# A graph layer's edge stage: fixed banks and addresses on TensorE, tile scores copied side by side by ScalarE

## The chip, the cores and the metric

The kernel runs on one core of a Trainium2 chip. A core has TensorE (PE in the profile, its weight loads PEld), VectorE (DVE), ScalarE (ACT), GpSimd (POOL) and SyncE (SP), each with an instruction queue of its own, and sixteen DMA engines. The metric is the time of one execution on the device, in microseconds; smaller is better. The comparison is made with the median of several runs.

## The reference

One layer of a graph network: attention over edges plus linear attention, then a mixture of experts. Only the edge part matters here. There are 6250 nodes of 512 features, 100000 edges sorted by target (`dst`), 8 heads of 64:

```python
xn = _layernorm(x, axis=-1)
feat_v = (feat @ W_val + b_val).reshape(N, HEADS, OUT_FEATS)
el = jnp.einsum('nhf,hf->nh', feat_src, attn_l)
er = jnp.einsum('nhf,hf->nh', feat_dst, attn_r)
e = el[src] + er[dst]
e = jnp.where(e >= 0, e, NEG_SLOPE * e)
exp_e = jnp.exp(e - e_max[dst])
denom = jax.ops.segment_sum(exp_e, dst, num_segments=N)
a = exp_e / jnp.maximum(denom[dst], 1e-16)
msg = feat_v[src] * a[:, :, None]
rst = jax.ops.segment_sum(msg, dst, num_segments=N)
```

## The kernel before

The kernel first makes tables (set-up), projects all nodes, does the linear attention, then the edge stage, and last the join and the experts. The nodes are 49 tiles of 128 (`NT`). The sorted edges are cut into 832 steps of up to 128 edges (`ST`), none of which spans two tiles; 16 steps (`U`) are a chunk, so 52 chunks (`NCH`). The first tiles hold over a hundred steps each, the last ones about eight, since the targets are spread unevenly. A step that is the last one of its tile "turns"; there are 48 turns between tiles.

For each step a gather (POOL, `indirect_dma_start`, L641) brings 128 rows of 520 floats (512 values and 8 source scores) of `v_table` into one of 32 slots of `vg` (two chunks). DVE makes a one-hot matrix `hot` of the targets (L1189, four steps at a time) and weights the rows (L1183, `step_pv`). PE multiplies `hot` by the rows in two halves of 260 columns, fp32, and adds them to the sums of the current tile in PSUM (L1569, `step_mm`): four matmul records a step.

Beside the steps of chunk c the scores of chunk c+1 are made, hand-placed between the steps: PE multiplies the transposed one-hot by the target scores of the tile, 24 columns of `er_flat` (`expanded`, one product a step, by `product` L1388, two after each of the steps in `BETWEEN`, for chunk c+2); DVE sums them and adds the source scores that the gathers brought (`scored`, L1129 to L1132: it waits for all 16 gathers of chunk c+1); PE transposes (`turned_e`, L1538, after step 1); DVE takes running maxima (`run_max`, `linked`, `joined_max`, after its steps 7, 9, 11), helped by small products of PE (after steps 3, 5) and by an exponential of ACT (`factor`); PE transposes back (`turned_max`, L1550, after step 8); DVE subtracts (`shifted`, L1165, after step 13) and ACT takes the exponential (`weights`, L768). Between two chunks PE closes the sums, DVE multiplies them by a factor per target (`rescaled`, `acc_kept`), and PE loads them again through the identity (L1589).

Which tile a step belongs to is known only at run time. A word per chunk (`chunk_tab`) holds the first tile and 16 bits, one for each step that turns. PE, in the kernel before, reads the words of three chunks, works out a bit, the tile and the pair of banks of every step, and an address in `er_flat` for each score product. At a turn it closes the old pair (two empty matmuls, L1558), waits, and opens the other pair; the two pairs alternate. ACT copies a pair of banks to `fin` after every step (`snapshot`, L774): for a step that does not turn it copies a dummy pair, and it does so only once PE is one step further; the places come from `room_tab`. SP stores each finished tile to `agg`.

POOL may gather into the slots of steps i and i+1 (i even) once both steps of the chunk two earlier are done:

```python
if later(c, 2) and i % 2 == 0:
    apart(pool, s("step_mm"), c * U + (i + 2 - 2 * U))
```

Of the kernel before, what the change touches and what calls it, by code (L numbers as in the profile page):

```python
# [17 lines left out]
P = 128  # L18
# [7 lines left out]
U = 16  # L26
# [22 lines left out]
PREP, DUMMY = 4, 5  # L49
BETWEEN = (2, 4, 6, 7, 9, 10, 11, 12)  # L50
# [10 lines left out]
    "e_xt", "e_ymm", "ends_in", "ends_out", "er_mm", "er_split", "ev_tp", "experts_in", "fac_in", "fl_mm",  # L61
    "fold_mm", "fold_out", "fold_v", "g_in", "g_mm", "g_out", "g_zero", "hot_t", "jn_den", "jn_m", "jn_x",
    "lg_mm", "lg_tp", "lg_xt", "lk_done", "lk_mm", "local_out", "m_in", "m_tp", "mx_b", "mx_mm", "mx_n1",
    "mx_n2", "mx_norm", "mx_out", "mx_q0", "mx_q1", "mx_q2", "mx_q3", "mx_qn", "mx_st0", "mx_st1", "mx_st2",
    "mx_st3", "p_exp", "p_row", "p_set", "pj_kexp", "pj_kf", "pj_kmin", "pj_ks", "pj_kv", "pj_q", "pj_qf",
    "pj_st0", "pj_st1", "pj_tp", "pj_tt", "pj_v", "pj_vout", "pj_x0", "pj_x1", "pj_x2", "pj_x3", "pj_xhi",
    "pj_xn", "pj_xt", "prep_link", "pw_hi", "pw_lo", "qf_st0", "qf_st1", "r_exp", "r_sum", "r_zeroed",
    "rb_mm", "rescaled", "rows_in0", "rows_in1", "rt_exp", "rt_link", "rt_mask", "rt_pos", "rt_rank",
    "rt_sub", "sc_mm", "sc_out", "sel_in", "sel_mm", "setup_in", "st_agg", "st_eps", "st_inv", "st_seen",
    "start_mm", "step_idx", "step_mm", "step_pv", "tab_begun", "tab_cols", "tab_mm", "tab_rows", "tables_in",  # L70
    "tabs_ready", "tabs_ready2", "tok_put", "v_set", "w_hi", "w_lo", "weights_in", "wo_in", "xn_st0",
    "xn_st1", "xn_st2", "xn_st3", "y_slots")
# [62 lines left out]
def turn_of(eng, bits, i):  # L135

    return eng.snap((bits >> (i + FIRST.bit_length() - 1)) & 1, min_val=0, max_val=1)


def room_of(eng, d):  # L140

    return eng.snap((d & 1) * (2 * D), min_val=0, max_val=2 * D)


def next_tile(eng, d, turn):

    return eng.snap((d + turn).with_bounds(min_val=0, max_val=NT - 1))
# [18 lines left out]
def gps_layer(nc, x, src_rows, dst_rows, dst_last, w_src, b_src, w_dst, b_dst, w_val, b_val, attn_l,  # L166
# [15 lines left out]
    with ExitStack() as ctx:  # L182
# [269 lines left out]
        def _(sp):  # L452
# [62 lines left out]
            for d in range(NT):  # L515
                tile_store(d, d % 2)
# [340 lines left out]
        def _(dve):  # L857
# [338 lines left out]
            def chunk(c, b, r, own):  # L1196
                more = not (isinstance(c, int) and c == NCH - 1)
                n, q = 1 - b, (r if b == 0 else r + 1)
                for i in range(U):
# [5 lines left out]
                    if i == 3 and later(c, 1):  # L1205
                        factored(c)
                        rescaled(c, room_of(dve, own[0][0]))
# [543 lines left out]
```

## Time and profile before

| what | value |
|---|---|
| median of 3 runs | 3460.86 us (3452.41 to 3469.01) |
| the profiled execution | 3474.82 us |
| its span, first to last instruction | 3473.0 us |
| PE busy in it | 2444.0 us, 70% |
| DVE busy | 1819.4 us, 52% |
| POOL busy | 1310.7 us, 38% |
| ACT busy | 912.0 us, 26% |
| mean granted clock of PE | 0.835 |

How to read it: a group of instructions has its line, engine, operation, what it writes and reads, its count, its busy time and the mean of one, and behind the bar the idle time of the engine just before them with what ended it. "issue" is time in which the engine waited for nothing that the profile shows. In a timeline each row begins with start and length in microseconds; the bracket is the idle time before it. Engine names with a q are sequencers or DMA queues.

### The profile page before, as it was taken

To read this page: it belongs to the slowest core of one execution; us is meant where nothing else is said; L and a number is where in the kernel's file an instruction comes from. 1 tells how busy PE (TensorE), PEld (TensorE's weight loads), DVE (VectorE), ACT (ScalarE), POOL (GpSimd) and SP (SyncE) were. 2 spreads that over 40 slices of the span, in tenths; PEclk is the share of its full clock that TensorE was granted. 3 is DMA by queue.
4 is the path that set the end of the run, shared out by engine and by line. 5 is a ranking of instruction groups with operands and counts; after the bars stand their busy time and mean duration, and the time that the engine had idled before them with its cause. 6 is when DMAs were issued, how large, how long until landed. Compare 5 with 4: busy or idle time off the path is not lost. (4 is left out here: it accounts for less than half of the span.)

```text
span 3473.0 us, 52870 instructions
## 1 busy us (share of the span) xinstructions
PE 2444.0 (70%) x11245; PEld 1778.4 (51%) x11246; DVE 1819.4 (52%) x3905; ACT 912.0 (26%) x1917; POOL 1310.7 (38%) x1406
## 2 busy tenths in 40 slices
PE   4999998566877777777777878788233329999400
PEld 3777775223555555555555555555233328888300
DVE  5444444686656565655656655555353334444333
ACT  0111111011333333333333323333443313333100
POOL 0100001202555555555555555552143342222244
PEclk8999998898888898898988888988555559999755
DMA  3122223654555555555655555553656634444576
GB/s 115 57 68 68 68 68 94 204 167 137 161 156 162 150 167 164 159 156 165 176 163 168 164 159 177 169 157 102 227 131 139 129 78 137 146 145 146 175 243 231
DMA packets 238266, 507.93 MB, mean 146 GB/s; under 512 B 50320, under 2 KB 76432, under 8 KB 238208
## 3 DMA queue, kind: packets, MB, share of 16 engines
q0 software_dynamic: 85936, 274.85, 28.0%
q1 hardware_dynamic: 134752, 196.94, 18.4%
q10 hardware_dynamic: 17520, 35.44, 3.1%
q8 instruction: 28, 0.46, 0.1%
q14 instruction: 30, 0.25, 0.0%
HBM read 394.73 MB, written 112.37 MB: 146 GB/s over the span
## 5 line engine op out<-in xcount | busy, mean ns | idle before, releaser
L641 POOL DMA_INDIRECT arena<-v_table,idx x832 | 883.1, 1061 | 889.9 <-PE ps L1569 668.1
L1569 PE MATMUL ps<-arena 128*128 128x260 f32 x3328 | 1045.8, 453 | 94.5 <-issue 69.3
L774 ACT ACTIVATE arena<-ps x832 | 501.8, 603 | 1071.7 <-PE ps L1569 812.4
L1569 PEld LDWEIGHTS ps<-arena 128*128 128x128 f32 x3328 | 656.9, 216 | 239.0 <-issue 145.0
L1388 PE MATMUL ps<-arena 128*128 (+4 forms) x1994 | 472.1, 333 | 174.8 <-issue 72.8
L1183 DVE TENSOR_TENSOR arena<-arena 128x512 f32<-128x512 f32 x832 | 537.6, 687 | 0.0
L1388 PEld LDWEIGHTS ps<-arena 128*128 128x128 f32 (+1 forms) x1994 | 302.3, 193 | 401.3 <-issue 281.1
L1393 PE MATMUL ps<-ident,arena 128*128 128x128 f32 x1128 | 213.9, 308 | 304.8 <-DVE arena L1261 246.0
L1393 PEld LDWEIGHTS ps<-ident,arena 128*128 128x128 f32 x1128 | 150.9, 159 | 326.3 <-DVE arena L1261 250.9
L681 POOL DMA_INDIRECT arena<-xn_table,e_idx x105 | 98.9, 942 | 282.8 <-PE ps L1393 262.6
L618 POOL TENSOR_SCALAR ag<-ag 128x1 f32<-128x1 f32 x49 | 10.7, 219 | 490.5 <-DVE ag L1000 490.4
L1340 DVE TENSOR_TENSOR xt_lo<-ps,xt_hi 128x512 fp32r<-128x512 f32 x105 | 72.6, 692 | 212.8 <-ACT xt_hi L841 183.6
L692 POOL DMA_INDIRECT arena<-y_table,slot_of x98 | 100.6, 1026 | 131.5 <-DVE arena L1379 79.0
L1172 DVE TENSOR_SCALAR r_all<-ps 128x8 f32<-128x8 f32 x51 | 8.5, 167 | 256.4 <-PE ps L1388 224.7
L1189 DVE TENSOR_TENSOR arena<-col_no,arena 128x512 f32<-128x512 f32 x208 | 141.8, 682 | 1.3
L818 ACT ACTIVATE arena<-arena,r_den 128x64 f32<-128x64 f32 x392 | 98.6, 334 | 155.6 <-DVE r_den L1246 155.5
L1388 PE MATMUL ps<-w_hi,xt_hi 128*128 x420 | 129.2, 308 | 2.6 <-issue 1.6
L1589 PE MATMUL ps<-arena,ident 128*128 128x260 f32 x204 | 66.1, 452 | 82.4 <-DVE arena L1180 49.8
L1243 DVE TENSOR_SCALAR r_den<-arena 128x8 f32<-128x8 f32 x49 | 8.6, 176 | 219.0 <-DMA arena<-agg 218.8
L1388 PE MATMUL ps<-w_hi,xt_lo 128*128 x420 | 119.4, 284 | 0.0
L1388 PE MATMUL ps<-w_lo,xt_hi 128*128 x420 | 118.4, 282 | 0.0
L1183 DVE TENSOR_TENSOR arena<-ps,r_all 128x512 f32<-128x512 f32 x51 | 35.3, 692 | 152.9 <-PE ps L1558 104.7
(269 smaller groups left out, 3535.5 us busy)
## 6 DMA issues: line engine op xcount, KB each, us to landing
y_table<-arena SPq DMA_DIRECT2D x105, 256.0 KB
arena<-local_table ACTq DMA_DIRECT2D x52, 512.0 KB
arena<-in_x SPq DMA_DIRECT2D x98, 256.0 KB
arena<-v_table,idx POOLq DMA_INDIRECT x832
v_table<-arena SPq DMA_DIRECT2D x49, 260.0 KB, 2.9
agg<-arena SPq DMA_DIRECT2D x49, 260.0 KB
arena<-agg SPq DMA_DIRECT2D x49, 260.0 KB
x_mix<-arena SPq DMA_DIRECT2D x49, 256.0 KB
```

Source lines behind the costliest of these rows:

```text
L641: pool.indirect_dma_start(vg[:, j % 2 * U + i, :], None, v_table, bass.IndirectOffsetOnAxis(ap=idx[:, j, i:i + 1], axis=0))\
L681: pool.indirect_dma_start(xg[:, j % 4, :], None, xn_table, bass.IndirectOffsetOnAxis(ap=e_idx[:, j:j + 1], axis=0)).then_inc(s(f"eg_in{j % ...
L692: pool.indirect_dma_start(cy[:, j * TOP + k, :], None, y_table, bass.IndirectOffsetOnAxis(ap=slot_of[:, t, k:k + 1], axis=0)).then_inc(s(f ...
L774: act.activation(halves(fin[:, bass.ds(room, DH)], HALF), halves(ps[:, bass.ds(room, 2 * D)], D)[:, :, 0:HALF], ACT.Copy).then_inc(s("act_ ...
L818: last = act.activation(da[:, j, cols], da[:, j, cols], ACT.Copy, scale=r_den[:, j, h:h + 1])
L1183: return dve.tensor_tensor(out_[:, :, 0:D // 2].rearrange("p i (h f) -> p i h f", h=H // 2), in_[:, :, 0:D // 2].rearrange("p i (h f) -> p ...
L1189: dve.tensor_tensor(hot[:, i // V], col_no[:].unsqueeze(1).broadcast_to([P, V, P]), dst_local[:, bass.ds(t, V)].unsqueeze(2).broadcast_to( ...
L1340: dve.tensor_tensor(xt_lo[:, slot, :], bank[slot], xt_hi[:, slot, :].bitcast(F32), ALU.subtract)\
L1388: last = pe.matmul(dst, a, b, start=(opened and i == 0), stop=(closed and i == n - 1))
L1393: last = pe.transpose(dst[:, c * P:(c + 1) * P], src[:, c * P:(c + 1) * P], ident[:])
L1569: last = pe.matmul(ps[:, bass.ds(acc + h * D, HALF)], hot[:, i // V, i % V, :], vg[:, b * U + i, h * HALF:(h + 1) * HALF], start=False, st ...
L1589: pe.matmul(ps[:, bass.ds(base + h * D, HALF)], ident[:], acc_kept[:, h, :], start=True, stop=False)
```

## The change

PE uses one fixed pair of banks (2 and 3) for the sums of every tile. At a turn it reads a register from a new table (`stored_tab`), waits until the tile before is stored, closes the pair and counts that (`tile_sum`), waits for ACT's snapshot of that very step, and opens the same pair again. Its waits for the weighted rows are made for two steps at once. It keeps one test and branch a step, now on a bit of one word.

ACT works out the tiles instead: before each snapshot it copies the 24 target scores of one step of chunk c+2 side by side into `er_cur`, from which PE's score products read at fixed addresses, in four groups of four: after steps 6, 10, 14 and at the chunk's end. A snapshot waits for the number of closings (`tile_sum`) instead of PE's step count. DVE no longer reads the words; five row operations of the set-up go (those for `odd`), and `fin` holds one tile. Cut to its core:

```diff
-PREP, DUMMY = 4, 5
-BETWEEN = (2, 4, 6, 7, 9, 10, 11, 12)
+DUMMY, ACC, PREP = 0, 2, 4
+BETWEEN = (6, 10, 14)
...
+            def tile_scores(i, d, word):
+                last = act.activation(er_cur[:, i * 3 * H:(i + 1) * 3 * H], er_flat[:, bass.ds(d * (3 * H), 3 * H)], ACT.Copy)
+                if i % V == V - 1:
+                    last.then_inc(s("er_set"), 1)
+                return next_tile(d, turn_of(word, i)) if i < U - 1 else d
+
-            def snapshot(t, room):
+            def snapshot(t, room, closings):
                 if later(t, 1):
                     act.wait_ge(*past("act_step", t))
-                act.wait_ge(s("step_mm"), t + 2)
+                act.wait_ge(s("tile_sum"), closings)
                 act.activation(halves(fin[:, bass.ds(room, DH)], HALF), halves(ps[:, bass.ds(room, 2 * D)], D)[:, :, 0:HALF],
                                ACT.Copy).then_inc(s("act_step"), 1)
 
             def chunk(c, b, r, own):
                 more = not (isinstance(c, int) and c == NCH - 1)
-                rooms = looked_up(ENGINE.Activation, room_tab, c * U, U, DUMMY * D)
+                ahead = not (isinstance(c, int) and c >= NCH - 2)
+                (d, word), (d2, word2) = own[0], own[-1]
+                if ahead:
+                    act.wait_ge(s("er_mm"), c + 2)
                 for i in range(U):
-                    snapshot(c * U + i, rooms[i])
+                    if ahead:
+                        d2 = tile_scores(i, d2, word2)
+                    turn = turn_of(word, i) if more or i < U - 1 else 1
+                    closings = (d + turn).with_bounds(min_val=0, max_val=NT)
+                    snapshot(c * U + i, turn * (2 * D), closings + 1)
+                    d = closings.with_bounds(min_val=0, max_val=NT - 1)
                     if not more:
                         continue
-                    if i == 4:
+                    if i == 5:
                         factor(c + 1)
-                    elif i == 7:
+                    elif i == 8:
                         weights(c + 1, 1 - b)
...
-            step_of(dve.tensor_scalar(odd, d_r, 0.5, -0.25, ALU.mult, ALU.add))
-            step_of(dve.tensor_scalar(odd, odd, ROUND, -ROUND, ALU.add, ALU.add))
-            step_of(dve.scalar_tensor_tensor(odd, odd, -2.0, d_r, ALU.mult, ALU.add))
-            step_of(dve.tensor_scalar(odd, odd, float(2 * D), -float(DUMMY * D), ALU.mult, ALU.add))
-            step_of(dve.tensor_tensor(odd, odd, turn, ALU.mult))
-            step_of(dve.tensor_scalar(room_tab[0:1, :], odd, float(DUMMY * D), None, ALU.add))
+            dve.tensor_scalar(stored_tab[0:1, :], d_r, 16.0, float(past("fin_st", 0)[1]), ALU.mult, ALU.add)
...
-            def expanded(c, first, n, d, bits):
-                if first == 0:
+            def expanded(c, g):
+                if g == 0:
                     pe.wait_ge(s("hot_t"), c + 1)
                     wait_past(pe, s("e_lin"), c, 1)
-                for i in range(first, first + n):
-                    last = product(spread[:, i * 3 * H:(i + 1) * 3 * H],
-                                   [(hot_t[:, i * P:(i + 1) * P], er_flat[:, bass.ds(d * (3 * H), 3 * H)])])
-                    if i < U - 1:
-                        d = next_tile(pe, d, turn_of(pe, bits, i))
+                pe.wait_ge(s("er_set"), c * (U // V) + (g + 1))
+                for i in range(g * V, g * V + V):
+                    cols = slice(i * 3 * H, (i + 1) * 3 * H)
+                    last = product(spread[:, cols], [(hot_t[:, i * P:(i + 1) * P], er_cur[:, cols])])
...
-            def step(t, i, b, d, turn):
-                acc = room_of(pe, d)
-                pe.wait_ge(s("step_pv"), t + 1)
-                for h in range(2):
-                    last = pe.matmul(ps[:, bass.ds(acc + h * D, HALF)], hot[:, i // V, i % V, :],
-                                     vg[:, b * U + i, h * HALF:(h + 1) * HALF], start=False, stop=False)
-                last.then_inc(s("step_mm"), 1)
-                other = ((acc + 2 * D) & (4 * D - 1)).with_bounds(min_val=0, max_val=2 * D)
-                with pe.If(turn):
-                    empty(acc, False, True)
-                    pe.wait_ge(s("fin_st"), d * 16 + past("fin_st", -16)[1])
-                    freed, = looked_up(ENGINE.PE, tile_tab, d, 1, past("act_step", ST)[1])
-                    pe.wait_ge(s("act_step"), freed)
-                    empty(other, True, False)
+            def half(i, b, h):
+                return pe.matmul(sums[h], hot[:, i // V, i % V, :], vg[:, b * U + i, h * HALF:(h + 1) * HALF], start=False, stop=False)
+
+            def step(t, i, b, word):
+                if i % 2 == 0:
+                    pe.wait_ge(s("step_pv"), t + 2)
+                half(i, b, 0)
+                half(i, b, 1).then_inc(s("step_mm"), 1)
...
+                with pe.If(word & (FIRST << i)):
+                    stored, = looked_up(ENGINE.PE, stored_tab, t, 1, past("fin_st", 16 * NT)[1])
+                    pe.wait_ge(s("fin_st"), stored)
+                    empty(False, True).then_inc(s("tile_sum"), 1)
+                    pe.wait_ge(*past("act_step", t + 1))
+                    empty(True, False)
...
                     elif i in BETWEEN and ahead:
-                        d2 = expanded(c + 2, BETWEEN.index(i) * 2, 2, d2, own[2][1])
+                        expanded(c + 2, BETWEEN.index(i))
                 if more:
-                    empty(room_of(pe, d), False, True).then_inc(s("acc_shut"), 1)
+                    empty(False, True).then_inc(s("acc_shut"), 1)
+                if ahead:
+                    expanded(c + 2, U // V - 1)
```

## Rows read from the trace of the kernel before

**Rows 1.** Edge stage by window: busy PE, PEld, DVE, ACT, POOL; clock, DMA, GB/s.
```profile
834.00:2432.00 1598.00, 1261.64 (x5036) 843.33 (x5036) 952.96 (x2154) 517.80 (x933) 873.70 (x849) 0.88 0.56 160
```

**Rows 2.** Groups by line in the edge stage, 834 to 2432 us.
```profile
L1569 PE MATMUL ps<-arena 128*128 128x260 f32 x3328 | 1045.8, 453 | 94.5 <-issue 69.3 <-DVE arena L1183 19.9
L641 POOL DMA_INDIRECT arena<-v_table,idx x800 | 851.7, 1065 | 880.1 <-PE ps L1569 668.1 <-issue 197.0 <-remote 15.0
...
L774 ACT ACTIVATE arena<-ps x831 | 501.2, 603 | 1071.5 <-PE ps L1569 812.4 <-issue 195.2 <-ACT arena L774 35.3
...
L1388 PE MATMUL ps<-arena 128*128 x800 | 121.3, 183 | 70.4 <-issue 63.6
```

**Rows 3.** One line each, L1538 and L641: min/median/max ns, first and last start.
```profile
L1538 PE MATMUL ps<-ident,arena x52: 272/328/476, 821.4 to 2395.3; 128*128 128x128 f32 x52
...
L641 POOL DMA_INDIRECT arena<-v_table,idx x832: 940/946/4117, 596.5 to 2390.7; - x167
```

**Rows 4.** Chain of waits, 2195 to 2300 us: start, length, piece.
```profile
2196.45 3.97 DMA arena<-v_table,idx
...
2201.20 0.48 PE ps L1538
...
2219.17 0.95 POOL arena L641
...
2227.10 3.63 DMA arena<-v_table,idx
...
2231.51 0.35 PE ps L1538
```

**Rows 5.** Timeline, PE's rows of 1500 to 1546 us.
```profile
1507.65 2.02 PE L1569 MATMUL ps<-arena 128*128 128x260 f32 x8
...
1524.34 1.14 PE L1569 MATMUL ps<-arena 128*128 128x260 f32 x4
...
1525.65 0.18 PE L1388 MATMUL ps<-arena 128*128 x1 [0.16 <-issue]
1526.11 1.14 PE L1569 MATMUL ps<-arena 128*128 128x260 f32 x4 [0.28 <-issue]
...
1532.22 0.39 PE L1558 MATMUL ps<-zeros 1*128 1x260 bf16 x2
1533.86 0.40 PE L1558 MATMUL ps<-zeros 1*128 1x260 bf16 x2 [1.24 <-issue]
...
1536.04 2.07 PE L1569 MATMUL ps<-arena 128*128 128x260 f32 x4 [1.02 <-issue]
```

**Rows 6.** Timeline of the same chunk: M, and two links of DVE.
```profile
1516.58 0.33 PE L1538 MATMUL ps<-ident,arena 128*128 128x128 f32 x1 [1.26 <-DVE arena L1132]
...
1525.17 0.48 DVE L1160 TENSOR_TENSOR_SCAN arena<-arena,f_l 128x128 f32<-128x128 f32 x1
...
1527.40 0.29 DVE L1165 TENSOR_TENSOR arena<-arena,ps 128x128 f32<-128x128 f32 x1
```

**Rows 7.** Timeline of the same chunk: two snapshots of ACT in a row.
```profile
1519.42 0.60 ACT L774 ACTIVATE arena<-ps  x1 [0.32 <-ACT arena L774]
...
1520.24 0.60 ACT L774 ACTIVATE arena<-ps  x1 [0.21 <-ACT arena L774]
```

**Rows 8.** Timeline of POOL: the third gather of a chunk.
```profile
2206.47 0.95 POOL L641 DMA_INDIRECT arena<-v_table,idx  x1 [4.51 <-PE ps L1569]
```

**Rows 9.** Timeline of DVE in the set-up: first row to go, and L970.
```profile
74.39 0.58 DVE L965 TENSOR_SCALAR arena<-arena 1x832 f32<-1x832 f32 x1
...
78.33 0.58 DVE L970 TENSOR_SCALAR arena<-arena 1x832 uint16<-1x832 f32 x1
```

**Rows 10.** Timeline of PE, start of the edge stage, with the second M.
```profile
828.11 1.20 PE L1388 MATMUL ps<-arena 128*128 x4 [1.28 <-DVE arena L1125]
829.48 1.20 PE L1388 MATMUL ps<-arena 128*128 x4 [0.16 <-issue]
...
838.04 0.42 PE L1538 MATMUL ps<-ident,arena 128*128 128x128 f32 x1
```

**Rows 11.** DMA queues, 834 to 1000 us: packets, MB, share of 16 engines.
```profile
q8 instruction: 10, 0.16, 0.4%
```

More of the change, by code:

```diff
@@ L132, in chunks, with turn_of, next_tile @@
         body(c, c % 2, c // 2, places(c, ahead + 1))
[L135 to L147, printed above, removed]
+def turn_of(word, i):
+    return (word >> (i + FIRST.bit_length() - 1)) & 1
+def next_tile(d, turn):
+    return (d + turn).with_bounds(min_val=0, max_val=NT - 1)
 def wait_past(eng, sem, t, lag):
@@ L793, in _ @@
             chunk_in(1, 1)
+            act.wait_ge(s("er_split"), 5)
+            for c, (d, word) in enumerate(chunk_places(ENGINE.Activation, 0, 2)):
+                if c:
+                    act.wait_ge(s("er_mm"), c)
+                for i in range(U):
+                    d = tile_scores(i, d, word)
             factor(0)
@@ L796, in _ @@
             chunk_in(2, 0)
[L797 removed]
+            chunks(act, chunk, lambda c, n: chunk_places(ENGINE.Activation, c, n), 2, 2)
             act.wait_ge(s("step_mm"), ST)
@@ L1230, in _ @@
             turned_hot(1, 1, 0)
-            chunks(dve, chunk, lambda c, n: chunk_places(ENGINE.DVE, c, n), 0)
+            chunks(dve, chunk, lambda c, n: (None,) * n, 0)
             def weights_lo(c):
@@ L1580, in chunk @@
             def chunk(c, b, r, own):
-                d, bits = own[0]
-                d2 = own[2][0] if len(own) > 2 else None
-                base = room_of(pe, d)
+                word = own[0][1]
                 more = not (isinstance(c, int) and c == NCH - 1)
@@ L1588, in chunk @@
                     for h in range(2):
-                        pe.matmul(ps[:, bass.ds(base + h * D, HALF)], ident[:], acc_kept[:, h, :], start=True, stop=False)
+                        pe.matmul(sums[h], ident[:], acc_kept[:, h, :], start=True, stop=False)
                 for i in range(U):
-                    turn = turn_of(pe, bits, i)
-                    step(c * U + i, i, b, d, turn)
-                    d = next_tile(pe, d, turn)
+                    step(c * U + i, i, b, word)
                     if not more:
@@ L1614, in _ @@
             pe.wait_ge(s("er_split"), 5)
-            begun = chunk_places(ENGINE.PE, 0, 2)
-            expanded(0, 0, U, *begun[0])
+            for g in range(U // V):
+                expanded(0, g)
             turned_e(0)
@@ L1620, in _ @@
             turned_max(0)
[L1621 to L1625 removed]
+            for g in range(U // V):
+                expanded(1, g)
+            empty(True, False).then_inc(s("tile_sum"), 1)
+            chunks(pe, chunk, lambda c, n: chunk_places(ENGINE.PE, c, n), 0)
             def logits(t):
```

70 lines of the change are left out of this document (33 added, 37 removed).

## Prediction, made before the changed kernel was run

> **What bounds the kernel now.** I read the busy time by stretch first, then the groups by line inside the edge stage, then the chain of waits through two chunks, then the timelines of single engines. The edge stage runs from 834 to 2432 us, 1598 of the 3473 us, and the change touches little else. In it no engine is full: PE is busy 1262 us (79%), POOL 874, DVE 953, ACT 518, at a granted clock of 0.88, so PE falls from 2.4 to 1.2 GHz for part of it [rows 1]. The stage repeats one period per chunk of 16 steps. As its mark M I take the transposition of the next chunk's scores (L1538), which PE meets after step 1 of each chunk. From the second M at 838.0 [rows 10] to the last at 2395.3 [rows 3] lie 50 periods, 31.15 us each.
>
> A period has two parts. The first is fixed by the gathers: the last gather of the next chunk may start only when the last step of the chunk before is done; in the chain the last gather starts at 2196.45, its rows land 3.97 us later, and PE stands at M at 2201.20; one period on it is 2227.10 and 2231.51 [rows 4]. So from the start of that gather to M it is 4.4 to 4.75 us, I take 4.5. The second part is PE's fourteen steps behind M, where the clue is the word "issue". Two steps with nothing between them take 2.02 us, where one alone takes 1.14: a pipelined step costs 0.88 us [rows 5]. With two score products between, one step starts at 1524.34 and the next at 1526.11, 1.77 us apart, and the products and the step wait for "issue", not for data [rows 5]. That is PE's own sequencer working out the tile's bits, bank and address, some ten small register instructions of roughly 0.1 us (an estimate: 0.34 us for one product with its three, four products in 1.20 us and the next group behind, [rows 10]). At the low clock a step takes 2.07 us [rows 5] and hides them.
>
> **Part by part.** *PE's addresses go.* Banks become fixed, the score products read one fixed tile, one test and branch a step stay. Nothing but the array limits a full-clock step then: fourteen steps cost 1.14 + 13 x 0.88 = 12.6 us; twelve score products at about 0.10 each 1.2 (the mean of 183 ns of [rows 2] overlaps its neighbours; if it does not, 2.2); M and the four small products about 1.6 (estimate, four at 0.2 to 0.4); the low clock: a matmul means 453 ns [rows 2] where a full-clock one takes 383, so roughly one step in six runs 0.95 us longer, 2.3 us if that share stays, about 1 if only the steps behind M are hit. Sum M to last step: 16.4 to 18.6, taken 17 us. Today it is 31.15 less about 6.9 (last step to M), 24.2 us. PE's own saving is thus 7 us a chunk, and the question is what comes late next.
>
> *The gathers come late next.* POOL's 800 gathers of the stage take 1065 ns each [rows 2], and one that waits for nothing starts 0.30 us behind the last: 1.365 us apart. A pair may start when both its steps are done. Pair 0 is free before M; the third gather waits for step 3 and began 5.27 us behind M at the low clock (2206.47 against 2201.20, after 4.51 us idle) [rows 4, 8]. With nothing between steps 2 and 3 that is 0.35 + 2.0 + 0.8 = 3.2 us at full clock, 5.1 at the low one, taken 4.0. Thirteen spacings lead from the third gather to the sixteenth: 17.75 us. With the 4.5 from above a period is 4.0 + 17.75 + 4.5 = 26.25 us. The chain shows this train already: from 2219.17 on it runs through POOL and no longer through PE [rows 4]. PE's last step at M+17 lies before the fifteenth gather's turn, M + 4.0 + 12 x 1.365 = M+20.4, so 3.4 us of PE's 7 buy nothing, but cover other losses. Spacing bounds: the median gather takes 946 ns [rows 3], 1.25 apart, which gives 24.7; 1.6 gives 29.3.
>
> *DVE's chain stays.* Behind M it needs 9.07 us until the joined maxima are written (1516.58 to 1525.65) and 11.1 until the shifted scores are (1527.69) [rows 6]. PE will reach its transposition behind step 8 at about M+9: even, at worst half a microsecond. DVE's bank lookup of one chunk in two goes; counted at nothing.
>
> *ACT gets the copies.* A step holds one copy of 128x24 and the snapshot. Two snapshots that hardly wait are 0.82 us apart (1519.42, 1520.24, 0.21 of it waiting) [rows 7]. The copy is not in the trace; it is bounded by 0.17 and 0.60 (the snapshot itself), taken 0.2, and some eight register instructions at under 0.1, partly beside the activations: p = 1.0 to 1.8 us a step, taken 1.1. The snapshots of steps that end no tile now wait for a count long reached and run ahead of PE; today 812 us of ACT's idle time end on PE [rows 2]. But ACT is in order: behind the wait for DVE's factor stand the copies for score groups 2 to 4, behind the wait for the shifted scores (M+11.1) an exponential, two DMA issues and seven steps. At p = 1.1 the last copy is done at about M+19.4, PE wants it at M+17.4. PE then reloads its sums some 1.5 us late, which ends before the gathers would let it pass M. Price 0 at p = 1.1; the cover is gone at about p = 1.6.
>
> *The end of a tile* (48 times). Today PE closes one pair of banks, reads a register and opens the other: 1532.22 to 1533.86, and a step follows at 1536.04 [rows 5]. Now the register comes first, then close, ACT's snapshot, open: PE waits at least 0.82 us more, and where ACT is behind (ends at steps 9 to 15) up to 3.3 us, since DVE holds ACT until M+11.1 while PE is at step 9 at M+9.5. Cost 2 to 4 us each. One such end in a chunk mostly fits under the 3.4 us of the gathers; in some 12 chunks with two it does not (about 3 us over), and at steps 2 or 3 it delays the third gather: spread over 50 periods about 1.05 us. Lower bound 0, upper bound 48 x 4 / 50 = 3.8. Forecast period: 26.25 + 1.05 = 27.3 us.
>
> *Outside the loop.* DVE's five row operations from 74.39 to 78.33 leave a chain on which PE waits: -3.9 us [rows 9]. The sixteen score products of chunk 1 ran at 0.34 us each before the first step [rows 10]; at 0.1 that is -4, together with chunk 0, whose copies ACT must first make, -5. The stage's last two chunks, with no gather behind them, give -4 (estimate).
>
> *A rule against it.* The instruction queue moved 10 packets at 834 to 1000 us, 0.4% of 16 engines, 1.06 us each [rows 11], and in the same view of 1000 to 2200 us it is absent: the loops of before stay loaded. The Trainium skill ("Runtime: NRT & Kernel Launch", section "Instruction fetch mechanics") says that an engine other than PE holds 32 KiB, 512 instructions, and that a taken branch out of the pages held forces a fetch. By that page the trace agrees for the loops of before, and ACT's loop, which grows by my count from some 150 to some 400 instructions, stays just inside.
>
> **Rivals.**
> 1. PE stays the limit: ends of tiles at 4 us uncovered, or gathers that slow under denser traffic. Period 28.5 to 30.2, saving 47 to 132 in the loop: 3315 to 3400 us. For it: the longest gather took 4117 ns [rows 3]. Against: the gaps on PE are named "issue".
> 2. The gathers run at 1.25 us and the ends are covered: 24.3 to 25.7 us, saving 272 to 342: 3105 to 3175 us. For it: the median gather [rows 3].
> 3. No change: the wait at M takes all that PE saves. That needs a gather spacing of (31.15 - 8.5) / 13 = 1.74 us; 3445 to 3475 us. Against: only PE's steps hold the gathers apart now.
> 4. Slower: ACT becomes the pace. Its 16 steps and some 1.5 us of other work exceed today's period when p is above (31.15 - 1.5) / 16 = 1.85 us, about 14 register instructions that hide behind nothing, if the running sums of tile bits are worked out anew each step. At p = 2.1 a period is 35.1: +198 - 13, about 3645 us. Against: the bound of 1.8 from the rows.
> 5. ACT's loop is fetched anew each pass: 25 passes, four blocks of 1.06 us, 106 us if none is hidden: up to 3365 us; ACT idles some 5 us a chunk before DVE's factor, so most would be.
>
> **How the numbers follow.** Saving: 50 x (31.15 - 27.3) = 192, and 3.9 + 5 + 4 = 13: 205 us. The profiled execution took 3474.8 us (span 3473.0), so it would take 3270; that execution is 0.4% above the median of 3460.9, from which I count: 3256 us. Forecast (26.3 to 28.5 us, 3195 to 3315) 0.48; rival 1 0.20; rival 2 0.12; rival 3 0.06; rival 4 0.10; rival 5 0.04. Faster: 0.48 + 0.20 + 0.12 + 0.04 = 0.84; same, within 0.5%, which is about what a measurement of this kernel can tell from no change, 0.06; slower 0.10. The range goes from within rival 2 to the end of rival 1: 3135 to 3395, leaving out 0.06 + 0.10 and a little of rival 2.
>
> **What would show it.** M to M near 27 us; steps of PE 0.88 us apart with score products between and no "issue" before them; POOL's gathers in one train of 0.30 us idle from step 3 on, and the wait at M put down to the gathers; snapshots of ACT ahead of PE's steps; PE waiting on ACT about 2 to 4 us at each tile's end. It is wrong if ACT's steps are over 1.6 us apart without a wait, if a gather's mean goes well over 1.07 us, or if the gap before each step stays.

## The result, and the profile after

The changed kernel takes 3382.8 us (median of 10 runs, 3364.7 to 3400.1) against 3464.5 us of the kernel before (10 runs beside them): ratio 0.977, 95% interval 0.974 to 0.980. On another chip, beside the experiments, it was 0.973 (0.968 to 0.977). Forecast was 3256 us. The sign is right, but between the medians 82 us came where 205 were forecast. The time lies outside the forecast's own band (3195 to 3315) and inside the whole range (3135 to 3395) only because the range takes in rival 1; that is no merit of the sum.

The profiled execution has a span of 3373.2 us, 99.8 less than the profiled one before; the loop alone can be compared there. From first and last M (now L1545; the second M lies 13.4 us behind the first) the 99.8 split into 11.4 us ahead of the second M (826.6 instead of 838.0), 82.4 us in the 50 periods (29.50 us each instead of 31.15), and 6.0 us behind the last. So the miss is in the loop, 82.4 us where 192 were forecast.

The edge stage by window, to set beside [rows 1]: busy PE, PEld, DVE, ACT, POOL; clock, DMA, GB/s.

```profile
820.00:2340.00 1520.00, 1134.79 (x5054) 819.19 (x5054) 956.16 (x2161) 643.49 (x1734) 864.81 (x849) 0.85 0.58 169
```

Groups by line of the same stretch, to set beside [rows 2] (count, busy us, mean ns, idle us ahead and what ended it):

```profile
L1575 PE MATMUL ps<-arena 128*128 128x260 f32 x3328 | 938.1, 430 | 0.7 <-DVE arena L1192 0.7
L637 POOL DMA_INDIRECT arena<-v_table,idx x800 | 849.2, 1062 | 799.4 <-PE ps L1575 569.4 <-issue 193.5 <-remote 36.5
...
L776 ACT ACTIVATE arena<-ps x832 | 501.9, 603 | 408.0 <-issue 324.2 <-PE ps L1565 61.6 <-remote 11.2
L767 ACT ACTIVATE arena<-arena 128x24 bf16 x800 | 173.3, 217 | 250.2 <-issue 205.3 <-PE ps L1397 32.2 <-remote 8.4
...
L1565 PE MATMUL ps<-zeros 1*128 1x260 bf16 x298 | 65.0, 305 | 115.7 <-ACT arena L776 101.5 <-issue 14.1
L1397 PE MATMUL ps<-arena 128*128 128x24 bf16 x816 | 52.7, 177 | 133.1 <-ACT arena L767 81.2 <-issue 50.8 <-DVE arena L1134 1.0
...
L1140 DVE TENSOR_TENSOR arena<-arena 128x128 f32<-128x128 f32 x51 | 14.9, 292 | 157.1 <-DMA arena<-v_table,idx 156.4 <-DVE arena L1138 0.6
```

The gaps ahead of PE's steps are gone: 94.5 us of idle time before, 0.7 now. In their place stand waits that the kernel before had less of or not at all: PE for ACT at tile ends (L1565, 101.5 us, 1.5 before) and for ACT's copies (L1397, 81.2 us, none before), and DVE for the gathered rows (L1140, 156.4 us, 84.9 before). A gather is as long as before, 1062 ns.

Line L1545, min/median/max ns, first and last start, answers to [rows 3]:

```profile
L1545 PE MATMUL ps<-ident,arena x52: 272/329/476, 813.3 to 2301.5; 128*128 128x128 f32 x52
```

One period, at full clock up to 1424 us (granted clock 1.00, behind it 0.77): PE's timeline (start, length; idle time ahead in brackets), for [rows 5]:

```profile
1407.04 0.27 PE L1545 MATMUL ps<-ident,arena 128*128 128x128 f32 x1
...
1410.53 0.39 PE L1565 MATMUL ps<-zeros 1*128 1x260 bf16 x2
1411.74 0.39 PE L1565 MATMUL ps<-zeros 1*128 1x260 bf16 x2 [0.82 <-ACT arena L776]
...
1416.49 1.92 PE L1575 MATMUL ps<-arena 128*128 128x260 f32 x8
...
1418.35 2.88 PE L1575 MATMUL ps<-arena 128*128 128x260 f32 x12
...
1422.56 1.12 PE L1575 MATMUL ps<-arena 128*128 128x260 f32 x4
1423.62 0.39 PE L1565 MATMUL ps<-zeros 1*128 1x260 bf16 x2
1425.53 0.26 PE L1397 MATMUL ps<-arena 128*128 128x24 bf16 x4 [1.52 <-ACT arena L767]
1425.64 1.12 PE L1600 MATMUL ps<-arena,ident 128*128 128x260 f32 x4
...
1435.45 0.47 PE L1545 MATMUL ps<-ident,arena 128*128 128x128 f32 x1 [6.93 <-DVE arena L1141]
```

and POOL's timeline of the same period:

```profile
1411.78 0.95 POOL L637 DMA_INDIRECT arena<-v_table,idx  x1 [0.30 <-issue]
1414.44 0.95 POOL L637 DMA_INDIRECT arena<-v_table,idx  x1 [1.71 <-PE ps L1575]
...
1418.19 1.09 POOL L637 DMA_INDIRECT arena<-v_table,idx  x1 [0.30 <-issue]
1420.97 1.93 POOL L637 DMA_INDIRECT arena<-v_table,idx  x1 [1.69 <-PE ps L1575]
1423.20 0.95 POOL L637 DMA_INDIRECT arena<-v_table,idx  x1 [0.30 <-issue]
...
1430.99 0.94 POOL L637 DMA_INDIRECT arena<-v_table,idx  x1 [0.30 <-issue]
```

PE ends its last step at M + 16.6, closes, waits 1.52 us for ACT's last copies, reloads, and then stands 6.93 us at the next M, because the sixteenth gather started only at 1430.99. The gathers were held up twice and never caught up: at 1414.44 by TensorE, whose step stood behind a tile's end, and at 1420.97 by something else. The view names TensorE there too, but the step that the gather waits for is the first of the two in the row at 1416.49, and it had ended 3.4 us before the gather started. I call such a wait a stop. So the gathers bind, as forecast, but not at the forecast pace. The table has the terms of the forecast beside the means over chunks 3 to 49, worked out from the starts of M and of every gather in each trace, and TensorE's side of the same round; the lower lines are of the experiments below.

| us | M to third gather | 13 spacings | sixteenth to M | M to last step | last step to reload | reload to M |
|---|---|---|---|---|---|---|
| forecast | 4.0 | 17.75 + 1.05 | 4.5 | 17 | | |
| before | 4.72 | 21.65 | 4.77 | 23.99 | 2.02 | 5.20 |
| changed | 3.97 | 20.61 | 4.98 | 19.38 | 3.91 | 6.30 |
| no tile ends | 4.25 | 19.46 | 4.64 | 16.63 | 3.50 | 8.24 |
| own step | 2.59 | 20.86 | 5.74 | 19.45 | 4.21 | 5.51 |
| half rows | 3.80 | 20.57 | 4.47 | 19.19 | 3.91 | 5.71 |
| early copies, own step | 2.69 | 20.52 | 4.84 | 18.95 | 2.50 | 6.63 |
| paced, two clearings | 2.97 | 21.97 | 4.38 | 18.86 | 1.55 | 8.89 |

Thirteen spacings at 1.25 us, the rate of gathers that wait for nothing, are 16.25 us. I sorted the 4.36 us above that by what stood at the gather: it began within 1 us of the end of its step (waiting for TensorE), 1.25 us a period; it followed a gather longer than 1.2 us, 1.35; neither, 1.77. Of the 1.77, 1.59 are about one stop a period of over 0.3 us. The view puts only part of them down to "remote" (POOL's row above, 36.5 us in the stage), most to a step that was long done.

### The profile page after: what moved, and what is told of

The parts are those of the page before. It is cut to its first block and busy times, and to the rows that moved or that the text cites. A ratio compares the mean times of both kernels' runs of the same rounds, so it can differ in the third digit from the quotient of the medians.

```text
span 3373.2 us, 50353 instructions
## 1 busy us (share of the span) xinstructions
PE 2309.4 (68%) x11245; PEld 1749.9 (52%) x11246; DVE 1814.3 (54%) x3898; ACT 1044.1 (31%) x2749; POOL 1301.4 (39%) x1406
## 3 DMA queue, kind: packets, MB, share of 16 engines
q0 software_dynamic: 85936, 274.85, 28.5%
## 5 line engine op out<-in xcount | busy, mean ns | idle before, releaser
L1575 PE MATMUL ps<-arena 128*128 128x260 f32 x3328 | 938.1, 430 | 0.7 <-DVE arena L1192 0.7
L1575 PEld LDWEIGHTS ps<-arena 128*128 128x128 f32 x3328 | 671.2, 212 | 117.9 <-issue 6.5
L1397 PE MATMUL ps<-arena 128*128 128x24 bf16 (+4 forms) x1994 | 397.3, 330 | 232.0 <-ACT arena L767 81.9
L1397 PEld LDWEIGHTS ps<-arena 128*128 128x128 f32 (+1 forms) x1994 | 262.0, 191 | 375.4 <-issue 162.5
L767 ACT ACTIVATE arena<-arena 128x24 bf16 x832 | 180.4, 217 | 260.6 <-issue 214.2
L1565 PE MATMUL ps<-zeros 1*128 1x260 bf16 x298 | 65.0, 305 | 115.7 <-ACT arena L776 101.5
L1397 PE MATMUL ps<-w_hi,xt_hi 128*128 x420 | 128.6, 306 | 2.6 <-issue 1.6
L1397 PE MATMUL ps<-w_hi,xt_lo 128*128 x420 | 118.8, 283 | 0.0
L1397 PE MATMUL ps<-w_lo,xt_hi 128*128 x420 | 117.8, 280 | 0.0
```

The lines of the kernel that those rows point to most:

```text
L767: last = act.activation(er_cur[:, i * 3 * H:(i + 1) * 3 * H], er_flat[:, bass.ds(d * (3 * H), 3 * H)], ACT.Copy)
L1397: last = pe.matmul(dst, a, b, start=(opened and i == 0), stop=(closed and i == n - 1))
L1575: return pe.matmul(sums[h], hot[:, i // V, i % V, :], vg[:, b * U + i, h * HALF:(h + 1) * HALF], start=False, stop=False)
```

## The experiments

Ratios are to the kernel before on the same chip, with 95% intervals; periods come from the M of each trace. The theories: F, ACT's loop is fetched anew each pass; H, the handshake at a tile's end; G, the train of gathers; the other letters are told where they come up.

**Is it ACT's instruction fetch?** The instruction queue of 1000 to 2200 us, absent there before, moves 102 packets in the changed kernel. ACT's loop holds 338 instructions, counted in the compiled program, against 148 before.

```profile
q14 instruction: 102, 0.84, 0.2%
```

ACT's timeline shows what this costs ACT at a back branch: snapshots 0.97 us apart, and then a gap of 5.27 us that ends on "issue".

```profile
1512.26 0.60 ACT L776 ACTIVATE arena<-ps  x1 [0.25 <-issue]
...
1513.23 0.60 ACT L776 ACTIVATE arena<-ps  x1 [0.25 <-issue]
...
1521.04 0.22 ACT L767 ACTIVATE arena<-arena 128x24 bf16 x1 [5.27 <-issue]
```

By the Trainium skill ("Runtime: NRT & Kernel Launch", section "Instruction fetch mechanics") an engine like ACT holds two blocks of 256 instructions, and a branch to a place outside them forces a fetch. The prediction took the sum, 512, and had a loop of some 400 stay "just inside". The trace shows that the size alone does not decide: 338 are fetched anew in every pass, five packets for two chunks. That agrees with the rule only if the loop touches three blocks; how it lies, no run here shows. Three edits of the loop: the copy's source fixed at tile 0 (244 instructions; the scores are then those of one tile), the same with four chunks a pass (some 480), and the loop written out.

```diff
-  last = act.activation(er_cur[...], er_flat[:, bass.ds(d * (3 * H), 3 * H)], ACT.Copy)
+  last = act.activation(er_cur[...], er_flat[:, 0:3 * H], ACT.Copy)
```

> Leaves out: ScalarE copies the scores of node tile 0 for every step, so the attention scores are wrong; every activation, wait and transfer stays. What goes is three register instructions a step: ScalarE's loop of two chunks has 244 instructions instead of 338. Theory F (instruction fetch: the long loop does not stay loaded, ScalarE stands still up to 5 us at each pass's end and 0.7 us at places within, and PE waits for its copies and snapshots): no gap at the loop's end, instruction packets of 1000 to 2200 us nearly gone, period 27 to 28 us, time 3270 to 3310. Theory H (PE's wait for the snapshot at each tile's end): period stays at 29.5, time 3360 to 3385. Theory G (the train of gathers, slower than 1.365 us apart): as H.

> Leaves out the same as the run with the fixed source, and has the same instructions a step; but ScalarE's loop holds four chunks a pass, some 480 instructions instead of 244. Theory F: it is fetched again each pass, the gaps at the loop's end are back (half as many passes, each longer), time 3340 to 3390. Theories H and G: the length of the loop does not matter, time as with 244 instructions.

```diff
-  chunks(act, chunk, lambda c, n: chunk_places(ENGINE.Activation, c, n), 2, 2)
+  for c in range(NCH):
+      chunk(c, c % 2, c // 2, chunk_places(ENGINE.Activation, c, 3))
```

> The changed kernel with ScalarE's edge loop written out, 52 chunks in a row, no branch back. Theory F in its first form (the branch back is what costs, straight code is fetched ahead): no gap of 5 us, period 27.5 to 28.5, time 3280 to 3330. F in its second form (every block of straight code costs about 0.7 us as well): some 70 blocks, time 3340 to 3380. H and G: 3370 to 3385.

Measured: 0.972 (0.969 to 0.975), 0.971 (0.966 to 0.975) and 0.973 (0.969 to 0.976); periods 29.62, 29.36 and 29.42 us. (All kernels ran slower on this chip, the kernel before 3492 us, so the times expected don't compare, the ratios and periods do.) The long pass still moves 62 packets and the loop written out 48; with the fixed source the queue has one left:

```profile
q14 instruction: 1, 0.01, 0.0%
```

The fetch is gone and the period is what it was. F falls: ACT loses that time where nothing waits for it.

**Is it the copies?** Fixed banks and counted closings as in the change, but TensorE reads the score products where it did before, and ACT copies nothing.

```diff
-BETWEEN = (6, 10, 14)
+BETWEEN = (2, 4, 6, 7, 9, 10, 11, 12)
...
-                    if ahead:
-                        d2 = tile_scores(i, d2, word2)
...
-  last = product(spread[:, cols], [(hot_t[:, i * P:(i + 1) * P], er_cur[:, cols])])
+  last = product(spread[:, cols], [(hot_t[:, i * P:(i + 1) * P], er_flat[:, bass.ds(d * (3 * H), 3 * H)])])
```

> One part alone: fixed banks, counted closings, one branch a step; the score products are addressed by PE as before and ScalarE copies no scores (loop of 212 instructions). Theory F: no fetch gaps; PE pays some 1.0 us for a pair of products at eight places, so about 5 us of the 7 us come back on PE, period 28.5 to 30, time 3330 to 3400. H: the handshake at 48 tile ends is still there, PE's wait on the snapshot some 100 us in all, time 3380 to 3440.

Measured: 0.976 (0.971 to 0.980), period 29.42 us. Half of the change gives all of its gain within the noise; something common holds all these kernels at 29.4 to 29.6 us.

**Gathers, handshake, or the large load?** Four kernels on one chip. First the load of 512 KB: some 3 us after it is issued GpSimd, ScalarE and VectorE were seen to stand still together (theory D).

```diff
+  n = P if isinstance(c, int) and c < 3 else 1
-  act.dma_start(locals_[:, b, :], ... .broadcast_to([P, U * P]))
+  act.dma_start(locals_[0:n, b, :], ... .broadcast_to([n, U * P]))
```

> The changed kernel, but from chunk 3 on the load that spreads a chunk's 16 rows of edge places over all 128 partitions (512 KB, issued by ScalarE after step 8) writes one partition only (4 KB); all waits and counts stay. What it leaves out: the fresh places of 127 partitions, so the output is not the reference's. Theories, told for the period between two transpositions of e (29.50 us in the changed kernel, 50 of them) as M to third gather 4.0 + 13 gather spacings 20.6 + sixteenth gather to M 5.0. D (burst): 1.8 us of the 20.6 are stretches in which GpSimd, ScalarE and VectorE all stand still some 3 us after this load is issued, with the DMA engines full; without the load the spacings sum to 18.5 to 19, the period is 27.3 to 28.0, and the ratio to the kernel before 0.945 to 0.960. H (handshake at tile ends) and the plain train of gathers: the load is hidden, the period stays at 29.3 to 29.6 and the ratio at 0.971 to 0.979.

Measured: 0.978 (0.974 to 0.982), period 29.41, spacings 20.53. D falls. Next the tile ends:

```diff
-  with pe.If(word & (FIRST << i)):
+  with pe.If(word & (FIRST << U)):
...
-  snapshot(c * U + i, turn * (2 * D), closings + 1)
+  snapshot(c * U + i, turn * 0, 1, 0)
```

> The changed kernel without the work at a tile's end: TensorE's test of the step's bit stays but is never true, so no closing, no wait for ScalarE's copy and no reopening; ScalarE copies the room that nobody writes at every step and waits for one constant count, which also shortens its loop from 338 to some 200 instructions. What it leaves out: the sums of all tiles but the last, so the output is not the reference's. H (handshake): the 101 us that TensorE waits for ScalarE at 43 tile ends come back nearly whole, period 27.3 to 27.7, ratio to the kernel before 0.945 to 0.952. G (train of gathers behind it): only what gathers wait for TensorE comes back, 1.2 us of a period, as periods with no tile end in them are 28.3 now: period 28.1 to 28.6, ratio 0.953 to 0.966.

Measured: 0.956 (0.952 to 0.961), period 28.39. TensorE is at its last step 16.63 us behind M, the forecast's 17, and yet the period shrinks by 1.1 us only, as G has it: the 13 spacings are still 19.46. With fewer waits for TensorE the stops grew, from 1.77 to 2.14 us a period by the same sorting. Then one wait per gather instead of one per pair:

```diff
-  if later(c, 2) and i % 2 == 0:
-      apart(pool, s("step_mm"), c * U + (i + 2 - 2 * U))
+  if later(c, 2):
+      apart(pool, s("step_mm"), c * U + (i + 1 - 2 * U))
```

> The changed kernel with one edit at GpSimd: each gather waits for the step that frees its own slot, where before each pair of gathers waited for the second step of the pair. Nothing is left out. G (train of gathers): where the train is level with TensorE, the even gather starts up to 0.9 us sooner; in 10 of 47 chunks the pair of the last two gathers is the one that waits, in the others the train has been late since an early pair: 0.1 to 0.5 us of a period, period 29.0 to 29.4, ratio to the kernel before 0.968 to 0.976. H (TensorE and the handshake bind): nothing, 29.5, ratio 0.974 to 0.980. A loss would mean that GpSimd's 8 more waits a chunk cost it time, by up to 0.1 us each: period 30.3, ratio 0.989.

Measured: 0.967 (0.963 to 0.971), period 29.04: a gain of 0.4 us, as G has it. Last, half of the gathers:

```diff
+  elif i % 2:
       pool.indirect_dma_start(vg[:, j % 2 * U + i, :], None, v_table, ...)\
-          .then_inc(s(f"rows_in{j % 2}"), 16)
+          .then_inc(s(f"rows_in{j % 2}"), 32)
```

> The changed kernel with half of the gathers: from chunk 2 on only the odd ones are issued (each counts double), so a chunk has 8 gathers and half the gathered bytes. What it leaves out: the fresh values of every second step, so the output is not the reference's. G (train of gathers): 13 spacings become 6 to 7, the gathers keep up with TensorE, and the period falls to TensorE's own round, M to last step 17 to 19.3, last step to reload 2.0 to 3.9, reload to M 5.2: 24.2 to 28.4, taken 26.2, ratio to the kernel before 0.905 to 0.957. H (handshake, TensorE and ScalarE bind): period 29.2 to 29.5, ratio 0.970 to 0.979.

Measured: 0.902 (0.898 to 0.905). The line of M:

```profile
L1550 PE MATMUL ps<-ident,arena x52: 272/328/477, 813.7 to 2042.9; 128*128 128x128 f32 x52
```

(2042.9 - 827.1) / 50 = 24.3 us. H would have left the period at 29.2 and more. The gathers bind.

**What of that was there before?** The same edit on the kernel before, with a run of the changed kernel, of half rows, and of a mended kernel on that chip.

> The kernel before with the edit that took the changed kernel's period to 24.3 us: from chunk 2 on only the odd gathers are issued, each counting double. It leaves out the fresh values of every second step. With the gathers out of the way this shows TensorE's own round before the change. If TensorE's steps were the limit there, as the prediction held, little comes back: M to last step 23.9, last step to reload 2.0, reload to M 5.2, so 30.0 to 31.1 us a period and a ratio of 0.975 to 1.0, and the change by itself is worth 6 us a period once the gathers don't bind. If the train of gathers bound the kernel before as it binds the changed one, the period falls to 27 to 28.5 and the ratio to 0.925 to 0.955, and the change is worth some 3 to 4 us.

> The changed kernel as it is, for a comparison on the same chip as the three runs beside it. Every theory: ratio to the kernel before 0.972 to 0.981, period 29.5 us.

Measured: 0.936 (0.931 to 0.940), and the changed kernel 0.973 (0.968 to 0.977), period 29.39.

```profile
L1543 PE MATMUL ps<-ident,arena x52: 272/328/476, 821.7 to 2181.7; 128*128 128x128 f32 x52
```

With its second M at 838.0 the period is 26.87 us, a little under the 27 to 28.5 expected if the gathers bound: 4.3 us come back, where TensorE's steps as the limit would have left no more than 1.1. But not all of it is the gathers. The window rows of the edge stage, first of the kernel before and then of the changed kernel, both with half the gathers, show a granted clock of 0.98 and 0.93, where it was 0.88 [rows 1] and 0.85:

```profile
840.00:2180.00 1340.00, 1103.68 (x4867) 740.51 (x4867) 919.16 (x2092) 496.02 (x897) 449.65 (x448) 0.98 0.37 110
```

```profile
830.00:2040.00 1210.00, 1018.40 (x4862) 746.39 (x4862) 917.19 (x2090) 613.21 (x1691) 530.56 (x448) 0.93 0.43 122
```

The step's matmuls mean 410 ns instead of 453 there, and 413 instead of 430 in the changed kernel. With 64 of them a chunk that is 2.75 us of the kernel before's 4.3, and 1.1 of the changed kernel's 5.1. So the gathers proper cost some 1.5 us a period before and 4.0 after the change; this is an estimate, which takes every shortened matmul to lie on the path. With the gathers out of the way the change is worth 26.87 - 24.32 = 2.55 us a period, against 1.65 with them, and not 7: M to last step falls from 21.4 to 17.6, but last step to M grows from 5.5 to 6.7.

```diff
+  w = DH if isinstance(c, int) and c < 2 else HALF
-  pool.indirect_dma_start(vg[:, j % 2 * U + i, :], None, v_table, ...)
+  pool.indirect_dma_start(vg[:, j % 2 * U + i, 0:w], None, v_table if w == DH else v_table.rearrange("n (k w) -> (n k) w", k=2), ...)
```

> The changed kernel with all 16 gathers a chunk, but of half a row each from chunk 2 on (260 of 520 numbers, 133 KB instead of 266 KB a gather). It leaves out half of every gathered row. P (GpSimd's own time for a gather, 0.95 us and 0.30 us behind it, binds the train, whatever it moves): spacings stay at 1.25 and more, the landing of the last gather gets shorter by up to 1 us, period 28.4 to 29.3, ratio to the kernel before 0.945 to 0.970. T (the DMA engines' time for the bytes binds it: the longer stops of the train end when all gathers but about one have landed): the stops, 1.8 us a period, go as well, period 26.3 to 27.6, ratio 0.915 to 0.945.

Measured: 0.964 (0.959 to 0.968), period 28.75. POOL's group:

```profile
L638 POOL DMA_INDIRECT arena<-v_table,idx x800 | 845.9, 1057 | 767.0 <-PE ps L1576 535.3 <-issue 192.4 <-remote 39.3
```

Half the bytes, and a gather still takes 1057 ns and 13 spacings 20.57 us; only the landing is 0.5 us shorter (4.47). P's figures came, T's did not: the bytes don't set the pace. Nor do full DMA engines make the stops: their busy share in the stage fell from 0.58 to 0.35, and the waits on remote stayed, 163 us from 840 to 2000 us against 132 in the changed kernel. (Each gather still fetched 128 rows; fewer rows were not tried.) The mended kernel, the run of the own step with this besides:

```diff
-  if ahead:
-      d2 = tile_scores(i, d2, word2)
+  for k in (2 * i, 2 * i + 1):
+      if ahead and k < U:
+          d2 = tile_scores(k, d2, word2)
```

> The changed kernel with each gather waiting for its own step (as in the run of the own step) and with ScalarE's 16 copies of tile scores made two a step in steps 0 to 7 instead of one a step in all 16. Nothing is left out. TensorE waits 81 us in all for the copies ahead of a group of score products (22 times), and its last group stands between the last step and the reload, which came to lie 3.9 us after the last step against 2.0 before the change. If that wait is on the path beside the gathers: last step to reload 2.0 to 2.8, period 28.2 to 28.9, ratio to the kernel before 0.950 to 0.965. If the train of gathers alone binds: as the run of the own step, 29.0, ratio 0.963 to 0.971. If the copies now hold up ScalarE's copies at tile ends in the first half of a chunk (0.2 us a step more, up to 1.7 us by step 7): 29.3 to 30.0, ratio 0.972 to 0.99.

Measured: 0.956 (0.951 to 0.961), period 28.03; computing all that the reference does, it beats both kernels (the changed one beside it: 0.973). PE's 86 us of waiting for copies (L1397 on ACT's L767 in the changed kernel beside it) are gone from the waits, the reload comes 2.50 us behind the last step instead of 4.10 in that kernel, and the period falls by 1.36 us. The own step gave 0.4 on another chip, so the early copies give about 1.0; by the control further on (28.42, on the chip where the changed kernel with its loop written out had 29.42) it is about 0.6.

**What stops the train?** Left were 1.7 to 2.1 us a period in which GpSimd starts no gather though its step is done. One case, from the run without tile ends, in the timelines of PE, POOL, DVE and ACT:

```profile
1125.71 0.38 PE L1400 MATMUL ps<-diag,hot_first 8*128 8x8 f32 x2
1126.02 1.14 PE L1578 MATMUL ps<-arena 128*128 128x260 f32 x4
...
1128.16 0.39 PE L1568 MATMUL ps<-zeros 1*128 1x260 bf16 x2
...
1128.07 0.95 POOL L637 DMA_INDIRECT arena<-v_table,idx  x1 [0.30 <-issue]
1131.53 0.94 POOL L637 DMA_INDIRECT arena<-v_table,idx  x1 [2.51 <-remote]
...
1130.83 0.17 DVE L1184 TENSOR_SCALAR r_all<-ps 128x8 f32<-128x8 f32 x1 [4.54 <-remote]
...
1127.95 0.60 ACT L776 ACTIVATE arena<-ps 128x520 f32<-128x520 f32 x1 [1.17 <-issue]
1130.09 0.22 ACT L767 ACTIVATE arena<-arena 128x24 bf16 x1 [1.53 <-issue]
```

PE's product that DVE's L1184 waits for ended at 1126.1. The gather at 1131.53 is the thirteenth of its chunk, and its pair waits for the fourteenth step, the one before the step shown at 1126.02; it had ended by 1125.8. Yet DVE starts 4.7 us after that product, and the gather 5.7 us after its step, 2.51 of them with GpSimd idle, "remote" standing for an end that the trace puts down to no engine of this core, and ACT crawls in the same stretch. With half of the gathers POOL shows no such wait. Theories: B, it comes of gathers that follow each other without a pause; S, of their number.

```diff
+  pool.memset(pace[:, k, :], 0.0)    # 128x64 once, or 128x128 twice, before each gather
   pool.indirect_dma_start(...)
```

> The run of the early copies once more, to have it on the same chip as the runs beside it. Every theory: ratio to the kernel before 0.951 to 0.962, period 28.0 us.

> The kernel of the early copies with one clearing of 128x64 numbers, which nobody reads, on GpSimd ahead of every gather, so that gathers no longer follow each other at 1.25 us but at about 1.4. Nothing is left out. Open is what makes the stops of the train (about 2 us a period, in which VectorE and ScalarE stand too, and whose end the trace puts down to no engine of this core but to a remote one; they are not there with half of the gathers). B (they come of gathers that follow each other without a pause): the stops go, waits that end on remote fall from over 100 us in all to under 20, 13 spacings make 13 x 1.4 + 1.7 = 19.9 against 20.5, period 27.3 to 27.9. S (they come of the number of gathers, however spaced): the stops stay, the spacings add up to 21.5 to 22.4, period 28.8 to 29.8, ratio 0.968 to 0.985.

> The same with two clearings of 128x128 numbers, for a spacing of about 1.65 to 1.7 us. Nothing is left out. B: no stops, waits on remote under 10 us, 13 spacings 21.5 to 22.8, period 29.0 to 30.2, ratio 0.972 to 0.992. S: the stops on top of that, period 30.5 to 32, ratio 1.0 to 1.02.

> The changed kernel with half of the gathers as in the run of half the gathers, but those of slots 0 to 7 instead of the odd ones, each counting double, so that eight follow each other as closely as GpSimd can issue them. It leaves out the fresh values of the second half of the steps. B: the stops come back, waits that end on remote 20 us and more in all where the odd gathers had none. S (number of gathers): none, as with the odd ones. The period is TensorE's own in both, 24 to 25, or 25 to 26.5 with the stops; ratio 0.895 to 0.935.

Measured: the control 0.960 (0.957 to 0.962), period 28.42; one clearing 0.960 (0.956 to 0.963), 28.68; two clearings 0.970 (0.968 to 0.972), 29.28; the first eight 0.905 (0.903 to 0.907), 24.89. Waits on remote, 840 to 2000 us: 149 us in the control (the sum of its rows), 152 with one clearing, and with two clearings these three rows, 9.5 us, none of them POOL's:

```profile
ACT arena L772 <- remote: 7.7, 3, 5.0
...
DVE arena L1180 <- remote: 1.4, 1, 1.4
...
DVE arena L1140 <- remote: 0.4, 2, 0.2
```

In the first eight they are 4.1 us. The run with one clearing says little on B: free gathers followed each other at 1.28 us there, not at the 1.4 intended. Neither theory holds as I put it: the first eight speak against B, as close gathers bring next to no stops there, and the two clearings against S, as all sixteen gathers stay and the stops nearly go. A train of sixteen close gathers stops; a train of eight, or one spread to 1.48 us, hardly does. A backlog that builds up over more than eight close gathers would fit, but that is argued, not shown; what fills up stays open. With two clearings free gathers follow each other at 1.48 instead of 1.25 us, 3.0 us for thirteen, and yet the thirteen take only 1.4 us more, since the stops nearly go; a net gain is not in it.

## Why the prediction was wrong, step by step

- **13 spacings, the step that failed.** Thirteen at 1.365 us, 17.75 in all, and 1.05 for tile ends were forecast, 20.61 measured: 1.8 us a period, 90 us in all. This term was mis-sized. That the gathers would bind was right, as the run with half of them shows (24.3 us). The allowance of 2.55 us above 16.25 covers the long gathers and the waits for TensorE (1.35 + 1.25 = 2.6). What it lacks are the stops, 1.77. They were in the kernel before too ([rows 2], 15.0 us on remote; 0.95 us a period by the same sorting), but less, and the gathers waited for TensorE 3.3 us a period besides. I took the free spacing from a train that TensorE kept breaking up. That the longer trains are what made the stops grow is argued; their cause stays open. The prediction's own upper bound, "1.6 gives 29.3", was the pace that came, 1.59. The prediction's sign of being wrong, a gather's mean well over 1.07 us, did not come (1062 ns): it watched the length of a gather, and the loss lay between gathers.
- **Sixteenth gather to M**, 4.5 forecast, 4.98 measured: in 22 of the 49 periods looked at PE comes to M later than the data, and the stretch is 5.44 us there against 4.60 in the others. 24 us in all. Together with the spacings, +1.81 and +0.48, this is the 2.2 us a period that are missing.
- **M to third gather**, 4.0, taken between 3.2 and 5.1: 3.97. Right, the exact figure by luck.
- **The end of a tile**, 2 to 4 us each and 1.05 us a period: PE waits 101.5 us on ACT there, and without the ends the period falls by 1.1. Right. (Ten chunks have two ends, not twelve, and only the first tile has over a hundred steps, 114; the second has 47.)
- **PE's side**: M to last step 17 without tile ends, 16.63 measured without them; steps 0.88 us apart, no "issue" ahead. Right as to what is left. The "7 us a chunk" also came as far as the last step, without the ends (24.0 to 16.6; with them to 19.4). But not all of it is the change's to give: with the gathers halved, at a clock of 0.98, the kernel before takes 21.4 itself, and last step to M grows by 1.2, so the change is worth 2.55.
- **ACT gets the copies, price 0**: p = 1.1 was taken, 0.97 measured, the copy 0.2 taken, 217 ns measured, and the reload late by 1.5 us forecast, 1.9 measured. But the price is not 0: making the copies early takes about 0.6 to 1 us off a period. That the late reload "ends before the gathers would let it pass M" holds for half of the chunks: PE is put down as waiting for DVE at M 27 times in 49 (64.0 us); in the others it comes later than its data.
- **Outside the loop**, 13: 11.4 ahead of the second M (8.9 forecast) and 6.0 behind the last (4).
- **Rivals.** Rival 1 has the number, 28.5 to 30.2 us, but not under its heading: PE is not the limit. Its second condition, slower gathers, is what happened, though not by traffic: neither half the bytes nor the missing load changed the spacings (20.57 and 20.53). Its first, tile ends, is a small part. Rival 5 was right that the loop may be fetched anew, and that most of it is hidden: all of it is, as far as the period shows. Rivals 2, 3 and 4 are out.

## What to carry to other kernels

When a step is sped up, the pace of what comes late next has to be read where that engine runs freely for as long as it will then have to, not where it was kept waiting: gathers that looked like 1.25 to 1.37 us each ran at 1.59. To find out what a saving on one engine can be worth at all, run both kernels with the suspected next limit halved, and read the granted clock beside it, which moves too. A wait that seems covered by another of about its length is not free in every round: moving sixteen small copies earlier was worth 0.6 to 1 us a period, the tile ends 1.1. And where a view names an engine as the one waited for, look when that engine's work ended; the stops hid behind TensorE's name.

## What was not expected of the hardware

- ACT's loop of 338 instructions was fetched in every pass (102 packets of 8 KB in 1200 us), one of 244 was not (1 packet); the gaps of up to 5.9 us before its copies did not show in the period.
- A gather of half rows takes GpSimd as long as one of whole rows: 1057 and 1062 ns.
- In long close trains of gathers GpSimd, VectorE and ScalarE stand idle at times although what they wait for is done (5.7 and 4.7 us late in the case shown); with two clearings between the gathers the waits on remote fall from 149 to 9.5 us, with half of the gathers there are none, and half the bytes a gather leave them (163 us).
- With less waiting for gathers the granted clock of the edge stage rose, from 0.88 to 0.98 before the change and from 0.85 to 0.93 after it, and with it the steps got shorter.
